# One load queue, unpadded weights, wider score matmuls, halved mask matmuls, six late banks and an fp32 first tile in a fused attention and mixture-of-experts kernel

## The diff under test

- All input loads are on SyncE's queue: x tile 0, x tile 1, w0, x tile 2, w1, the rest of x, then the experts. x is laid out on the host so that a partition's rows are contiguous, and the layer norm's groups are four instead of three.
- Wq, Wk, Wv come without padding (w0 and w1 together about 350 KB instead of 788). VectorE zeroes a tile wp of 128x1536; ScalarE (WQ) and VectorE (WK) spread the weights into it.
- q is laid out by blocks of 32 queries with both sets side by side, so that a score matmul has 64 stationary columns; 16 calls per unit instead of 32.
- The far mask is a 128x128 tile that holds its pattern in each half of the partitions; the mask matmul of bank b contracts over one half, 64 rows.
- Expert units after the last score piece use the four score banks as well, six in rotation.
- In tile 0 (WHOLE) probabilities and v stay fp32: no splitting (PH, PL, V2), 8 matmuls instead of 16 per unit.
- The router's logits take 4 matmuls instead of 6, with one more addition on VectorE. The additions of epsilon go from GpSimd to VectorE. Fillers are 15 instead of 20. The order lists of all engines are new.

```diff
-LN1_GROUPS = ((0, 2), (2, 3), (3, 5))
+LN1_GROUPS = ((0, 1), (1, 2), (2, 3), (3, 5))
+WHOLE = (0,)
...
+LATE = PE_ORDER.index(("ST", UNITS - 1))
+LATE_RING = [tag for tag in PE_ORDER[LATE:] if tag[0] == "M"]
+LATE_BANKS = 2 + RG
...
-        q = sb("q", [P, GROUPS, SETS, BLOCK], F32)
+        q = sb("q", [P, GROUPS, BLOCK // QB, SETS, QB], F32)
...
-            sp.dma_start(xh[:, 0:2, :], x_in[0:2 * P, :].rearrange("(t p) d -> p t d", p=P)).then_inc(x_loaded[0], 16)
-            sp.dma_start(xh[:, 2, :], x_in[2 * P:3 * P, :]).then_inc(x_loaded[1], 16)
...
+            sp.dma_start(xh[:, 0, :], x_in[:, 0:DIM]).then_inc(x_loaded[0], 16)
+            sp.dma_start(xh[:, 1, :], x_in[:, DIM:2 * DIM]).then_inc(x_loaded[1], 16)
+            sp.dma_start(w0[:, :], w0_in[:, :]).then_inc(w_loaded[0], 16)
+            sp.dma_start(xh[:, 2, :], x_in[:, 2 * DIM:3 * DIM]).then_inc(x_loaded[2], 16)
+            sp.dma_start(w1[:, :], w1_in[:, :]).then_inc(w_loaded[1], 16)
+            sp.dma_start(xh[:, 3:5, :], x_in[:, 3 * DIM:5 * DIM]).then_inc(x_loaded[3], 16)
...
-            act.dma_start(w0[:, :], w0_in[:, :]).then_inc(w_loaded[0], 16)
-            act.dma_start(w1[:, :], w1_in[:, :]).then_inc(w_loaded[1], 16)
...
+                if kind == "WQ":
+                    act.wait_ge(w_loaded[k], 16)
+                    act.wait_ge(zeroed, 1)
+                    nc.scalar.activation(wp[:, k, :, P:GW].rearrange("p c (b n) -> p c b n", n=QB)[:, :, :, ROW_K:ROW_K + HD],
+                                         raw_w[k][:, W_Q:W_V].rearrange("p (c b d) -> p c b d", c=KC, d=HD), ACT.Copy).then_inc(wq_laid, 1)
...
+            nc.vector.memset(wp[:, :, :, :], 0.0)
...
-                    for j in range(SETS):
-                        for s in range(P // QB):
-                            at = t * P + s * QB
-                            for b in range(RG):
-                                last = nc.tensor.matmul(a_ps[grp(s), b, j * KEYS:(j + 1) * KEYS], q[grp(b), g, j, at:at + QB],
-                                                        kst[grp(b), g, at:at + KEYS], start=True, stop=True)
+                    for s in range(P // QB):
+                        at, half, col = t * P + s * QB, s % 2, s // 2 * KEYS
+                        for b in range(RG):
+                            last = nc.tensor.matmul(a_ps[half * SUB:(half + 1) * SUB, b, col:col + KEYS], q[grp(b), g, at // QB, :, :],
+                                                    kst[grp(b), g, at:at + KEYS], start=True, stop=True)
...
                     for b in range(RG):
-                        nc.tensor.matmul(a_ps[:, b, 0:PER_TILE * P], ident_b[:, :], far[:, :, :].broadcast_to([P, PER_TILE * SETS, SUB]), start=True, stop=False)
+                        half = slice(b % 2 * SUB, (b % 2 + 1) * SUB)
+                        one = ident_b[half, half].rearrange("p (s n) -> p s n", s=1).broadcast_to([SUB, PER_TILE * SETS, SUB])
+                        nc.tensor.matmul(a_ps[:, b, 0:PER_TILE * P], far[half, :], one, start=True, stop=False)
...
+                    if t in WHOLE:
+                        for a in range(PER_TILE * PAIRS):
+                            v = v1[:, (PER_TILE * t + a // PAIRS) * GROUPS + g, :]
+                            last = nc.tensor.matmul(heads_out(k, HD + 1)[:, a, :], prob2[:, k % 2, a * P:(a + 1) * P], v, start=True, stop=True)
...
-                    parts = [(x, c, lo) for c in range(KC) for x, lo in ((x2_h, 0), (x2_h, EXPERTS), (x2_l, 0))]
+                    for c in range(KC):
+                        nc.tensor.matmul(mb[:, 0:2 * EXPERTS], x2_h[:, c, toks], rw[:, c, :], start=(c == 0), stop=False)
+                        last = nc.tensor.matmul(mb[:, 0:EXPERTS], x2_l[:, c, toks], rw[:, c, 0:EXPERTS], start=False, stop=(c == KC - 1))
```

More of the change, by code:

```diff
@@ L50 @@
 GW = P + SETS * P
-W_SMALL = KC * GW
-W_BK, W_BQ, W_EDGE = W_SMALL, W_SMALL + GROUPS, W_SMALL + GROUPS + GROUPS * SETS
+BLOCKS = GW // QB
+W_Q = KC * HD
+W_V = W_Q + KC * SETS * RG * HD
+W_BK = W_V + KC * GROUPS * HD
+W_BQ, W_EDGE = W_BK + GROUPS, W_BK + GROUPS + GROUPS * SETS
 W0_ALL = W_EDGE + 2
-W1_ALL = W_SMALL + KC * EXPERTS
+W_R = W_V
+W1_ALL = W_R + KC * EXPERTS
 B_ALL = DIM + EXPERTS
@@ L123 @@
 A_RING = [tag for tag in PE_ORDER if tag[0] in ("S", "SF")]
+LATE = PE_ORDER.index(("ST", UNITS - 1))
+LATE_RING = [tag for tag in PE_ORDER[LATE:] if tag[0] == "M"]
+E_RING = [tag for tag in E_RING if tag not in LATE_RING]
+LATE_BANKS = 2 + RG
 def nth(order, tag):
@@ L163, in build @@
         misc = ps("misc", [P, 2, 512])
+        wp = sb("wp", [P, GROUPS, KC, GW], F32)
         w0 = sb("w0", [P, W0_ALL], F32)
@@ L194, in build @@
         v3 = sb("v3", [P, SUBS * GROUPS, VW + 1], BF16)
+        v1 = sb("v1", [P, SUBS * GROUPS, HD + 1], F32)
         nm = sb("nm", [P, 2, SETS, P], F32)
-        qm = sb("qm", [P, 2, SETS, P], F32)
+        qm = sb("qm", [P, 2, P // QB, SETS, QB], F32)
         prob2 = sb("prob2", [P, 2, PER_TILE * 512], F32)
@@ L213, in build @@
         lg = sb("lg", [P, TILES, EXPERTS + 8], F32)
+        lb = sb("lb", [P, TILES, EXPERTS], F32)
         m8 = sb("m8", [P, TILES, 8], F32)
@@ L226, in build @@
         y = sb("y", [P, TILES, DIM], F32)
-        x_loaded = [sem(f"x_loaded{n}") for n in range(3)]
+        x_loaded = [sem(f"x_loaded{n}") for n in range(len(LN1_GROUPS))]
         w_loaded = [sem(f"w_loaded{g}") for g in range(GROUPS)]
@@ L249, in build @@
         passed_dve = sem("passed_dve")
-        wg = (w0, w1)
+        raw_w = (w0, w1)
         def misc_bank(tag):
@@ L256, in e_bank @@
         def e_bank(tag):
+            if tag in LATE_RING:
+                n = LATE_RING.index(tag) % LATE_BANKS
+                return a_ps[:, n, :] if n < RG else e_ps[:, n - RG, :]
             return e_ps[:, E_RING.index(tag) % 2, :]
@@ L260, in unit_bank, with heads_out @@
             if k == LAST_M and half == 1:
-                return a_ps[:, 0, 0:DIM]
+                return misc[:, (len(M_RING)) % 2, 0:DIM]
             return e_bank(("M", k))[:, half * DIM:(half + 1) * DIM]
+        def heads_out(k, w):
+            return misc_bank(("PV", k))[:, 0:PER_TILE * PAIRS * w].rearrange("p (a w) -> p a w", w=w)
         def grp(b):
@@ L270, in w_cols @@
         def w_cols(g, c, first, n):
-            at = c * GW + first
-            return wg[g][:, at:at + n]
+            return wp[:, g, c, first:first + n]
         def bq_c(g, j):
@@ L287, in q_tokens, with q_blocks, by_block @@
             return slice(t * P, (t + 1) * P) if k < 4 else slice(2 * P, BLOCK)
+        def q_blocks(k):
+            toks = q_tokens(k)
+            return slice(toks.start // QB, toks.stop // QB)
+        def by_block(t):
+            return t.rearrange("p (s n) -> p s n", n=QB)
         def wait_q(engine, t, g):
@@ L299, in wait_low, with wait_prob @@
                 engine.wait_ge(pl_dve, nth(DVE_ORDER, ("PL", k)))
+        def wait_prob(engine, k):
+            if k // GROUPS in WHOLE:
+                engine.wait_ge(pv_full, nth(PE_ORDER, ("PV", k)))
+            else:
+                wait_low(engine, k)
         def wait_expert(engine, e):
@@ L334, in _ @@
                 if kind == "XRL":
-                    sp.dma_start(x1[:, :, :], x_in[HALF:HALF + BLOCK, :].rearrange("(t p) d -> p t d", p=P)).then_inc(xr_loaded, 16)
+                    sp.dma_start(x1[:, :, :], xr_in[:, :]).then_inc(xr_loaded, 16)
+                if kind == "ROWS":
+                    sp.dma_start(rows[:, :], rows_in.broadcast_to([P, B_ALL])).then_inc(rows_loaded, 16)
                 if kind == "Y":
@@ L357, in _ @@
                                             pattern=[[-1, P]], channel_multiplier=1).then_inc(masks_up, 1)
-                    nc.gpsimd.affine_select(out=far[:, :, :], in_=far[:, :, :], compare_op=ALU.is_ge, fill=FAR, base=0,
-                                            pattern=[[0, 1], [-1, SUB]], channel_multiplier=1).then_inc(masks_up, 1)
-                    pool.wait_ge(masks_up, 2)
-                    nc.gpsimd.affine_select(out=far[:, :, :], in_=far[:, :, :], compare_op=ALU.is_ge, fill=FAR, base=WINDOW - 1,
-                                            pattern=[[0, 1], [1, SUB]], channel_multiplier=-1).then_inc(masks_up, 1)
+                    for r in range(2):
+                        part = far[r * SUB:(r + 1) * SUB, :]
+                        pool.wait_ge(masks_up, 1 + r)
+                        nc.gpsimd.affine_select(out=part, in_=part, compare_op=ALU.is_ge, fill=FAR, base=0,
+                                                pattern=[[1, P]], channel_multiplier=-1).then_inc(masks_up, 1)
+                    for r in range(2):
+                        part = far[r * SUB:(r + 1) * SUB, :]
+                        pool.wait_ge(masks_up, 3 + r)
+                        nc.gpsimd.affine_select(out=part, in_=part, compare_op=ALU.is_ge, fill=FAR, base=WINDOW - 1,
+                                                pattern=[[-1, P]], channel_multiplier=1).then_inc(masks_up, 1)
```

(122 more changed lines are left out.)

77 lines of the change are left out of this document (40 added, 37 removed), and 63 rows, old and new, of tables (ACT_ORDER, DVE_ORDER, PE_ORDER, POOL_ORDER).

## What the kernel has to compute

```python
x = x + attn(layernorm(x), Wq, bq, Wk, bk, Wv, bv, Wo, bo)   # x: 4 x 1024 x 256, fp32
x = x + ffn(layernorm(x), router_w, router_b, expert_w)

# attn: 16 heads of 16, 2 key/value groups, a window of 64 keys per query
idx = arange(s)[:, None] + arange(64)[None, :]                # keys padded by 32 at both ends
scores = einsum('bgrsd,bgswd->bgrsw', qg, k_win)
out = einsum('bgrsw,bgswd->bgrsd', softmax(scores), v_win) @ Wo + bo

# ffn: 16 experts of 256 x 256, top 6 of the softmax of the router's logits
for e in range(16):
    out = out + x @ expert_w[e] * gate[:, e:e+1]
```

## Baseline

| | before |
|---|---|
| median of 3 runs | 119.16 us (118.39 to 120.89) |
| the profiled execution: its time | 117.57 us |
| its span on the slowest core | 115.7 us (8 cores: 112.4 to 115.7) |
| TensorE busy | 100.0 us (86%) |
| VectorE, ScalarE, GpSimd busy | 72.5, 49.1, 59.6 us |
| DMA | 7.24 MB, nearly all before 29 us |
| the chain of waits | PE 65%, DVE 17%, issue 7%, DMA 6% |

### Its profile

How to read it: one execution, slowest core, us unless ns; L and a number is a source line. 1 busy time by engine, 2 the same in 40 slices (tenths; PEclk the granted TensorE clock), 3 DMA queues, 4 the chain that set the end, 5 groups by cost and what they waited for, 6 DMA issues and landing times.

```text
span 115.7 us, 3116 instructions; the slowest of 8 cores (112.4 to 115.7 us)
## 1 busy us (share of the span) xinstructions
PE 100.0 (86%) x1200; PEld 78.4 (68%) x1200; DVE 72.5 (63%) x200; ACT 49.1 (42%) x102; POOL 59.6 (52%) x72
## 2 busy tenths in 40 slices
PE   2981799969699989789599999989999999899980
PEld 1761787758478756658387878867788777577760
DVE  4025536977438699976997678946770659033682
ACT  2300157849196884087438656160246202522000
POOL 4006730882987397618614769939147344634400
PEclk9999589999999999999999999999999999999997
DMA  0988999982000000000000000000000000000202
GB/s 8 230 234 243 324 325 278 249 279 93 3 6 0 6 8 3 6 0 6 0 0 6 0 0 3 0 0 0 6 0 0 0 0 0 0 0 0 91 6 91
DMA packets 3486, 7.24 MB, mean 63 GB/s; under 512 B 336, under 2 KB 2064, under 8 KB 3472
## 3 DMA queue, kind: packets, MB, share of 16 engines
q1 hardware_dynamic: 3040, 6.10, 18.1%
q10 hardware_dynamic: 432, 0.95, 2.9%
HBM read 6.52 MB, written 0.52 MB: 61 GB/s over the span
## 4 chain that ended last, share of the span: by engine, by line
PE 65%; DVE 17%; issue 7%; DMA 6%; ACT 2%; POOL 1%; DVEq 0%; POOLq 0%; ACTq 0%
PE e_ps L846 32%; PE e_ps L761 7%; DMA xh<-x_in 6%; PE a_ps L799 4%; PE e_ps L750 4%; PE a_ps L779 4%; DVE ld L509 3%; PE misc L820 3%; PE a_ps L791 3%; DVE nm L590 2%; DVE acc L664 2%; PE misc L834 2%; PE misc L785 1%; DVE rw L556 1%; ACT prob L452 1%
## 5 line engine op out<-in xcount | busy, mean ns | idle before, releaser
L846 PE MATMUL e_ps<-we_h,x_h 128*128 128x512 f32 x62 | 25.7, 415 | 1.0 <-ACT tmp L486 1.0
L846 PE MATMUL e_ps<-we_h,x_l 128*128 128x512 f32 x62 | 24.5, 396 | 0.0
L846 PE MATMUL e_ps<-we_l,x_h 128*128 128x512 f32 x62 | 24.5, 395 | 0.0
L389 POOL TENSOR_TENSOR prob_l<-prob,prob_h 128x1024 f16<-128x1024 f32 x8 | 17.4, 2172 | 13.2 <-ACT prob_h L458 13.2
L486 ACT ACTIVATE tmp<-e_ps,gate 128x256 f32<-128x256 f32 x28 | 11.8, 473 | 18.1 <-PE e_ps L846 18.1
L402 POOL TENSOR_TENSOR acc_p<-acc_p,tmp 128x512 f32<-128x512 f32 x8 | 10.7, 1338 | 13.2 <-ACT tmp L486 13.0
L664 DVE SCALAR_TENSOR_TENSOR acc<-e_ps,gate,acc 128x256 f32<-128x256 f32 x24 | 11.6, 483 | 9.0 <-PE e_ps L846 4.7
L846 PEld LDWEIGHTS e_ps<-we_h,x_h 128*128 128x128 f32 x62 | 11.6, 188 | 5.5 <-ACT tmp L486 1.8
L382 POOL TENSOR_TENSOR we_l<-we_raw,we_h 128x512 fp32r<-128x512 f32 x8 | 10.3, 1289 | 6.9 <-ACT we_h L447 6.9
L846 PEld LDWEIGHTS e_ps<-we_h,x_l 128*128 128x128 f32 x62 | 11.6, 188 | 2.8
L846 PEld LDWEIGHTS e_ps<-we_l,x_h 128*128 128x128 f32 x62 | 11.7, 189 | 1.9
(11 more groups left out here) (119 smaller groups left out, 175.9 us busy)
## 6 DMA issues: line engine op xcount, KB each, us to landing
we_raw<-ew SPq DMA_DIRECT2D x8, 512.0 KB, 13.9
x<-x_in SPq DMA_DIRECT2D x1, 512.0 KB, 13.2
out<-y SPq DMA_DIRECT2D x4, 128.0 KB, 1.7
w<-w_in ACTq DMA_DIRECT2D x1, 400.0 KB, 8.3
w<-w_in ACTq DMA_DIRECT2D x1, 388.0 KB, 6.8
xh<-x_in SPq DMA_DIRECT2D x1, 256.0 KB, 7.0
xh<-x_in SPq DMA_DIRECT2D x2, 128.0 KB, 7.9
wo<-wo_in SPq DMA_DIRECT2D x1, 256.0 KB, 12.1
```

Source lines behind the costliest of these rows:

```text
L389: nc.gpsimd.tensor_tensor(prob_l2[:, k % 2], prob2[:, k % 2], prob_h2[:, k % 2], ALU.subtract).then_inc(pl_pool, 1)
L846: last = nc.tensor.matmul(eb, x[:, c, toks], w[:, 2 * g:2 * g + 2, c, :], start=(n == 0), stop=(n == len(parts) - 1))
```

## Expected

The prediction took TensorE to bound the kernel. Its terms, 3.5 + 1.2 + 3.3 + 0.5 = 8.5 us off 119.16, gave 110.6 us; it said 110.2 us because the middle could give more, range 106.8 to 114.2.

## On the chip

Faster: a run takes 7.6% less time than it did.

| | before | changed |
|---|---|---|
| median | 120.03 us (118.39 to 122.73, 4 runs) | 111.33 us (109.96 to 112.1, 4 runs) |
| ratio | | 0.924, 95% interval 0.909 to 0.939: faster |
| the profiled execution: its time | 117.57 us | 110.87 us |
| its span on the slowest core | 115.7 us | 108.6 us (8 cores: 104.2 to 108.6) |
| TensorE busy, all records | 100.0 us x1200 | 97.8 us x926 |

In some executions one die shows a lower clock and the time is longer, as in the profiled one of the changed kernel (0.966 and 0.982); the ratio leaves these out, and where two medians stand as 111.33/109.8 us (before: 120.03/118.8 us), the second leaves them out too.

The account below looks back on a forecast made before the run.

Parts of the forecast that it names:

- the start: Kernel head: x at 4 to 5 us, transposes near 7.5 us; 3.5 us earlier, plus 1.2 us from a full clock.
- 3.5 us of time: Kernel head: x loads alone first on one queue let the transposes start near 7.5 us, 3.5 us earlier.
- 1.2 us of clock: Kernel head: fillers end near 6.6 us, so the clock should hold; first chunk's Q and K save 1.2 us.
- the attention: Attention units: 4.8 us net of TensorE, counted as 3.3 us because VectorE is busy 4.90 of 5 us.
- the late banks and the tail: Kernel end: six late banks remove little, 0.5 us with the shorter tail, since TensorE is nearly full.
- the first term: The start at the kernel's head: 3.5 us from earlier transposes and 1.2 us from the clock.
- 4.8 us of TensorE's time: Attention: net TensorE saving from scores, mask and the router's joined columns, less about 1 us for fp32 tile 0.
- The scores: Attention: score matmuls by 64 columns halve 64 records in each of 8 units, saving 3.6 us of TensorE.
- the masks: Attention: mask by halves lets pairs of matmuls overlap, 0.60 us a unit to about 0.4, 1.5 us in all.
- the router's logits: Router: joined columns save 0.7 us of TensorE.
- the fp32 tile: Tile 0 in fp32: takes 2.2 us of GpSimd twice and the like from ScalarE, costs TensorE about 1 us.
- a risk for VectorE: Rival: x comes no sooner and new orders stall VectorE in attention, 118.5 us; within 2% 0.05, slower 0.02.

Follow-up runs that it names:

- two kernels near the changed one: Changed kernel with its input loads as before, 111.26/111.26 us; changed kernel with ScalarE's and GpSimd's expert conversions reordered to meet late loads later, 110.92/110.5 us.

## Looking back

### Why the prediction came out right in its sum and not in its terms

The forecast was 110.2 us (106.8 to 114.2) by these terms: 4.7 us for the start (3.5 us of time and 1.2 us of clock), 3.3 us for the attention, and 0.5 us for the late banks and the tail, 8.5 us together. Measured were 111.33 us against 120.03 us, 8.7 us less. That the sum came out right is luck: the first term, of which most does not reach the end, stands against two that were too small and against the new order lists, for which the sum had no term at all.

**Main cause.** TensorE's shorter work in the attention (scores of 64 columns, masks over 64 rows) is the largest part for which a run shows the reason, and the new order lists come beside it. With the 32-column scores and full-row masks put back alone the kernel took 114.69 us, where two kernels near the changed one took 110.5 to 111.3 us beside it: 3.4 to 4.2 us, of which about 1 us is a longer stop of TensorE. With the order lists of before and everything else new it took 113.74 us, beside 112.09 us for the changed kernel and 120.08 us for the one before: the lists make 1.7 us by these medians and up to 4.2 us by which executions are compared. With tile 0's probabilities split in 16-bit halves again, in the new lists, it took 114.1 us, about 3 us more than those two. With the new loads undone it took 111.26 us: level with the changed kernel's 111.33 and 112.09 us, and at most 3 us above it by the ratios to the kernel before, 0.949 and 0.924. These shares overlap and don't add up to the whole.

**The start: right in its mechanism, mostly absent from the end.** The forecast had the transposes at 7.5 us; they came at 7.02 us on the slowest core and at 7.8 us in the median of the cores. x was there by 3.76 us, ahead of the 4 to 5 us estimated, and the eight projection matmuls took 1.13 instead of 2.05 us at full clock. Two things were wrong. First, the 3.5 us were the slowest core's, which began latest of the eight in the kernel before: in the median the transposes come 2.2 us earlier and the first exponential 2.4 us, partly since VectorE waits 0.98 us for a later tile ahead of the copy that TensorE needs. The 1.2 us of clock were that core's too: only 3 of the 8 had a low clock at the head. Second, I took an earlier start for an earlier end. In the changed kernel TensorE comes earlier to a place where it stops:

```profile
20.77 0.58 PE L860 MATMUL a_ps<-kst,q 32*64 32x96 f32 x31
23.59 0.24 PE L860 MATMUL a_ps<-kst,q 32*64 32x96 f32 x1 [2.23 <-issue]
```

These are lines of its timeline on core 7. 31 of the 32 records of a score unit run, then nothing for 2.23 us, and nothing in the trace releases the last one. Where it stopped on other cores (7 of 8), it was before that same record. With the loads as before there are 5 more filler pieces, 10 more matmuls, ahead of it, and the stop falls exactly 10 matmuls earlier in the same unit (its timeline on core 1):

```profile
23.42 0.55 PE L860 MATMUL a_ps<-kst,q 32*64 32x96 f32 x21
24.65 0.41 PE L860 MATMUL a_ps<-kst,q 32*64 32x96 f32 x11 [0.68 <-issue]
```

So the place is a number of instructions and no point of the program: 209 matmul records stand ahead of the stop in both. The kernel before stops too, on all 8 cores, after 212 records, after 335 or after both, for 0.8 to 2.6 us together (its timeline on core 2):

```profile
21.12 0.42 PE L779 MATMUL a_ps<-kst,q 32*32 32x96 f32 x22 [1.72 <-issue]
...
27.66 0.59 PE L799 MATMUL a_ps<-qm,kst 32*128 32x128 f32 x9 [0.84 <-issue]
```

So the stop is nothing new, and by itself it does not eat the lead. What is new is the low clock after it: 1.7 or 3.4 us of full clock per core, against none or 1.7 us in the kernel before. With the loads as before only 2 of 8 cores stop, for 0.68 us, and one falls to the low clock there; the other low stretches are at the head. With the later expert loads held back until after it, the stop was gone on all 8 cores, and the second exponential came at 26.6 instead of 29.2 us. That fits a fetch of instructions that the 2 MB of expert loads hold up, but no run shows the fetch itself: the records of the instruction queue are too few to see which one TensorE waited for. The Trainium skill ("Runtime: NRT & Kernel Launch", section "Instruction fetch mechanics") says that the sequencer fetches the next 16 KiB block through its own DMA queue while it runs the current one, and that crossing a boundary is mostly hidden. The trace agrees on blocks of 16 KB in an instruction queue, and differs on hidden: 0.7 to 2.6 us were lost on 7 of 8 cores, in a stretch (18 to 25 us) in which the DMA engines were 72 to 94% busy, 89% in the median.

**The clock: held where I looked, lost later.** At the head it stayed at 2.4 GHz on all 8 cores (in a second execution on 7). But 7 of 8 cores of the changed kernel fell to 1.2 GHz after such a stop, from 23 to 26 us on, for 3.4 to 6.8 us:

```profile
26.69 1.65 PE L832 MATMUL e_ps<-xT,wp 128*128 128x192 f32 x4
...
40.97 0.92 PE L832 MATMUL e_ps<-xT,wp 128*128 128x192 f32 x4
```

These are two lines of core 7: the same four K matmuls of 192 columns take 1.65 us at the low clock and 0.92 us at full clock. Summed over 8 to 56 us as missing share of the full clock, this is 1.7 or 3.4 us per core (in a second execution none to 5.1 us), against none or 1.7 us in the kernel before. The one core that did not stop fell as well, later (32 to 35 us), and in the second execution one core stopped for 1.0 us and never fell while two others fell at 24 us without a stop of 0.4 us. So the stop and the low clock go together often and not always; what brings the clock down stays open. With the late loads held back, no core fell before 31 us, but all did after it, for 1.7 to 5.1 us each.

**The attention: too small, and for the wrong reason.** I expected 4.8 us of TensorE's time and took 3.3 us of it, since VectorE was busy 4.90 of 5 us in one window. That fullness belonged to the order of the old list (a 1.46 us piece for the router's weights, and expert conversions, between two attention pieces) and not to the work: VectorE is busy 6.50 of 10 us there now, against 9.65. The sizes were off too. The scores gave 2.6 us and not 3.6, the masks 1.7 us (1.5 said), the router's logits about 0.9 us (0.7 said), and the fp32 tile cost 2.6 us and not 1 (a PV unit takes 1.86 us against 0.56 us, twice). The net is 2.6 us of TensorE's time. Yet putting back scores and masks alone cost 3.4 to 4.2 us, and splitting tile 0 again about 3 us, although it gives TensorE time back. For tile 0 I had put GpSimd's freed 2.2 us in each of two units aside as another engine's idle time. In the new lists they matter: with the split put back, one PV unit waited 5.8 us, behind GpSimd's list. In the kernel before no PV unit waited for GpSimd, so how much of the measured gain came this way stays open.

**The lists: no term.** The forecast named the new lists only as a risk for VectorE. They are worth 1.7 to 4.2 us, though the lead of the start shrinks in them: with the old lists and the new loads it is still 2.8 us at the fourth exponential, with the new ones 0.3 to 1.2 us, and the new ones win that back and more behind it.

**The late banks: too small.** 0.5 us forecast for banks and tail; put alone into the kernel before, the banks shorten the stretch after the eighth exponential from 49.2 to 47.5 us, and the time from 119.51 to 117.4 us with ranges that overlap. "TensorE is nearly full" was read from busy shares, while two waits for ScalarE, 1.0 us together, stood in the page. The changed kernel has 46.8 us there. The remaining 0.7 us can be the router's logits (0.36 instead of 0.58 us a tile) or the spacing of the expert matmuls, 0.229 instead of 0.233 us each over about 186 of them, whose cause no run here settles.

### What to carry to other kernels

A gain at the head has to be followed through the kernel, on all cores and not on the slowest alone: 2.4 us of it had become 0.3 us at the fourth unit, behind a low clock that had moved from the head into the attention. An engine that is busy 98% of a window bounds it only with that list; ask which of its pieces need not stand there, and whether a step on a slow engine (2.1 us on GpSimd per unit) lies between two pieces of the critical one. And check a sum term by term, with one part undone at a time and the changed kernel itself beside it; a right total had three wrong terms in it, and one was missing.

### What the runs showed of the hardware that I had not expected

- TensorE stops without a release at a fixed count of its instructions, up to 2.6 us, in a stretch in which 512 KB loads keep the DMA engines 89% busy (median of the cores); with these loads held back the stop is gone on all 8 cores. 10 more matmuls ahead moved it 10 matmuls earlier in the program. The count is 209 matmul records in the changed kernel, and 212 and 335 in the one before.
- Twice as many stationary columns with half the records took score matmuls from 7.9 to 5.3 us, not to the half; mask matmuls over 64 rows instead of 128, alternating halves, went from 4.8 to 3.1 us.
- Eight fp32 products with 17 columns (16 records) take 1.86 us where 16 products of 16 bits with 49 columns take 0.56 us; splitting again still cost about 3 us in these lists, where one PV unit then waited 5.8 us for GpSimd.
